# Phases of a state-space kernel from doubled 32-bit integers on VectorE, with the front stages of ScalarE and GpSimd in another order

## The edit

The fractions of the phases are no longer made from products. VectorE scales the fraction of one step by 2^32 into a 32-bit integer and doubles the run of steps by integer additions, which wrap at a turn, in three groups of rows (16, 16 and 32 pairs). ScalarE reads the integers and takes the factor 2^32 out in the scale of the sine; its 8 parts now hold 64 phases rather than 63. GpSimd makes no turns; it makes the exponents of chunks 1 to 7, seven in place of three, and ScalarE one activation for chunks 1 and 2 and one for chunks 3 to 7. The order on ScalarE, on GpSimd and in the first coefficients is another one. The integers lie in parts of x_t and dec.

```diff
 NPH = PH_RUN + MID + 1
+PH_ONE = PH_RUN + 1
 PH_FIRST = PH_RUN + 2
...
 ROUND = 1.5 * 2.0 ** 23
+TURN = 2.0 ** 32
 RSQRT_MAGIC = float(0x5F3759DF)
...
 PJ = NJ // PHASE_PARTS
-NRUN = NPH - PH_FIRST
 E1_BUFS = 4
 NEG_BUFS = 3
-FRAC_BUFS = 5
-DEC_EARLY, DEC_BATCH = 3, 6
+TURN_GROUPS = [(0, 2 * PJ), (2 * PJ, 4 * PJ), (4 * PJ, NJ)]
+DEC_FIRST, DEC_EARLY, DEC_BATCH = 1, 3, 8
 ROOT2 = float(np.sqrt(2.0))
...
         ea = ExitStack()
-        steps = sb("steps", [P, NPH + NDEC], stack=ea)
+        steps = sb("steps", [P, PH_FIRST + NDEC], stack=ea)
         cos_t = sb("cos_t", [P, NJ, NPH], stack=ea)
...
         sin_neg = [sb(f"sin_neg{n}", [P, CJ, MID], stack=ea) for n in range(NEG_BUFS)]
-        frac = [sb(f"frac{n}", [P, PJ, NRUN], stack=ea) for n in range(FRAC_BUFS)]
         c_all = sb("c_all", [P, 2, NJ, NC], stack=ea)
...
         frac_first = sb("frac_first", [P, NJ, PH_FIRST], stack=ea)
-        steps_i = sb("steps_i", [P, NPH + NDEC], I32, stack=ea)
+        steps_i = sb("steps_i", [P, PH_FIRST + NDEC], I32, stack=ea)
         pars = sb("pars", [P, 5, NJ], stack=ea)
-        small_names = ["dt", "em", "u", "ar", "em2", "aim2", "tnh", "sh", "q2", "xr", "xi", "t0", "t1"]
+        small_names = ["dt", "em", "u", "ar", "em2", "aim2", "tnh", "sh", "q2", "xr", "xi", "t0", "t1", "s1"]
         small = sb("small", [P, len(small_names), NJ], stack=ea)
...
         tab_re, tab_sum, tab_dif = (bank[n][:, :].rearrange("p (j l) -> p j l", l=L0) for n in (4, 5, 6))
-        whole = bank[7][:, 0:PJ * NRUN].rearrange("p (j n) -> p j n", n=NRUN)
+        turn_homes = [x_t[:, 4, 0:KVB, :], x_t[:, 5, 0:KVB, :], dec[:, NJ * 3 // 4:NJ, :]]
+        turns = [home.rearrange("p a b -> p (a b)").rearrange("p (w j) -> p w j", w=MID).bitcast(I32) for home in turn_homes]
...
         par_loaded = sem("par_loaded")
-        b_c_loaded = sem("b_c_loaded")
+        b_loaded = sem("b_loaded")
+        c_loaded = sem("c_loaded")
         raw_loaded = [sem(f"raw_loaded{n}") for n in range(SLOTS)]
...
         half_sine_ready = sem("half_sine_ready")
-        turns_ready = sem("turns_ready")
+        turns_doubled = sem("turns_doubled")
         exponents_ready = sem("exponents_ready")
...
             sp.dma_start(pars[:, 0:3, :], par[:, 0:3, :]).then_inc(par_loaded, 16)
-            sp.dma_start(pars[:, 3:5, :], par[:, 3:5, :]).then_inc(b_c_loaded, 16)
-            sp.dma_start(c_all[:, :, :, :], c_in).then_inc(b_c_loaded, 16)
+            sp.dma_start(pars[:, 3:5, :], par[:, 3:5, :]).then_inc(b_loaded, 16)
+            sp.dma_start(c_all[:, :, :, :], c_in).then_inc(c_loaded, 16)
...
-            for (a, n, step, base) in ((PH_E0, L0, L1, MID), (PH_RUN, MID + 1, 1, 0), (NPH, L1, 1, 0), (NPH + L1, L0, L1, 0)):
+            for (a, n, step, base) in ((PH_E0, L0, L1, MID), (PH_RUN, 2, 1, 0), (PH_FIRST, L1, 1, 0), (PH_FIRST + L1, L0, L1, 0)):
                 g.iota(steps_i[:, a:a + n], pattern=[[step, n]], base=base, channel_multiplier=0).then_inc(steps_counted, 1)
...
-            def turn_part(n):
-                js = slice(n * PJ, (n + 1) * PJ)
-                g.tensor_tensor(cos_t[:, js, PH_FIRST:NPH], bcast(sm["u"][:, js], 2, NRUN),
-                                bcast(steps[:, PH_FIRST:NPH], 1, PJ), ALU.mult).then_inc(turns_ready, 1)
-
             def exponents(c):
...
                 g.tensor_tensor(dec[:, js, :], bcast(sm["ar"][:, js], 2, L1),
-                                bcast(steps[:, NPH:NPH + L1], 1, k), ALU.mult).then_inc(exponents_ready, 1)
+                                bcast(steps[:, PH_FIRST:PH_FIRST + L1], 1, k), ALU.mult).then_inc(exponents_ready, 1)
...
             pool.wait_ge(steps_ready, 1)
-            pool.wait_ge(u_ready, 1)
-            pool.wait_ge(angle_ready, 1)
-            for n in range(PHASE_PARTS):
-                turn_part(n)
-            pool.wait_ge(b_c_loaded, 32)
+            pool.wait_ge(ar_ready, 1)
+            for c in range(DEC_FIRST, DEC_BATCH - 1):
+                exponents(c)
+            pool.wait_ge(c_loaded, 16)
             g.tensor_tensor(c_sum[:, :, :], c_all[:, 0, :, :], c_all[:, 1, :, :], ALU.add).then_inc(channels_summed, 1)
-            for c in range(DEC_EARLY, DEC_BATCH):
-                exponents(c)
-            for c in range(NCH):
+            powers(0)
+            exponents(DEC_BATCH - 1)
+            for c in range(1, NCH):
                 powers(c)
...
-            def phases(n, angle, js, cols):
-                act.wait_ge(angle_ready, n + 1)
+            def phases(n, angle, js, cols, turn):
                 a.activation(cos_t[:, js, cols], angle, ACT.Abs).then_inc(trig_ready, 1)
-                a.activation(sin_t[:, js, cols], angle, ACT.Sin, scale=-TURN_IN).then_inc(trig_ready, 1)
+                a.activation(sin_t[:, js, cols], angle, ACT.Sin, scale=-TURN_IN / turn).then_inc(trig_ready, 1)
                 act.wait_ge(trig_ready, 3 * n + 1)
-                a.activation(cos_t[:, js, cols], cos_t[:, js, cols], ACT.Sin, bias=half_pi[:, 0:1], scale=-TURN_IN)\
+                a.activation(cos_t[:, js, cols], cos_t[:, js, cols], ACT.Sin, bias=half_pi[:, 0:1], scale=-TURN_IN / turn)\
                  .then_inc(trig_ready, 1)
...
             def phase_part(n):
-                phases(n + 1, frac[n % FRAC_BUFS][:, :, :], slice(n * PJ, (n + 1) * PJ), slice(PH_FIRST, NPH))
+                js = slice(n * PJ, (n + 1) * PJ)
+                group = min(n // 2, len(TURN_GROUPS) - 1)
+                j0 = js.start - TURN_GROUPS[group][0]
+                act.wait_ge(turns_doubled, group + 1)
+                phases(n + 1, turns[group][:, :, j0:j0 + PJ].rearrange("p w j -> p j w"), js, slice(PH_ONE, NPH), TURN)
...
                 js = slice(CHUNKS[c0][0], sum(CHUNKS[c1 - 1]))
-                act.wait_ge(exponents_ready, c1 - c0)
+                act.wait_ge(exponents_ready, c1 - DEC_FIRST)
                 a.activation(dec[:, js, :], dec[:, js, :], ACT.Exp).then_inc(decay_ready, c1 - c0)
...
                 for j in range(j0, j0 + k):
-                    ins = a.activation(dec[:, j, :], steps[:, NPH:NPH + L1], ACT.Exp, scale=sm["ar"][:, j:j + 1])
+                    ins = a.activation(dec[:, j, :], steps[:, PH_FIRST:PH_FIRST + L1], ACT.Exp, scale=sm["ar"][:, j:j + 1])
                 ins.then_inc(decay_ready, 1)
...
-            for c in range(DEC_EARLY):
+            for c in range(DEC_FIRST):
                 decays(c)
-            phases(0, frac_first[:, :, :], slice(0, NJ), slice(0, PH_FIRST))
-            a.activation(sm["sh"], frac_first[:, :, PH_RUN + 1], ACT.Sin, scale=-0.5 * TURN_IN).then_inc(half_sine_ready, 1)
-            act.wait_ge(half_sine_ready, 1)
+            decays_at_once(DEC_FIRST, DEC_EARLY)
+            act.wait_ge(angle_ready, 1)
+            phases(0, frac_first[:, :, 0:PH_ONE], slice(0, NJ), slice(0, PH_ONE), 1.0)
+            a.activation(sm["s1"], frac_first[:, :, PH_ONE], ACT.Sin, scale=-TURN_IN).then_inc(half_sine_ready, 1)
+            a.activation(sm["sh"], frac_first[:, :, PH_ONE], ACT.Sin, scale=-0.5 * TURN_IN).then_inc(half_sine_ready, 1)
+            act.wait_ge(half_sine_ready, 2)
             a.activation(sm["q2"], sm["sh"], ACT.Square, scale=ROOT2).then_inc(half_sine_ready, 1)
...
             a.activation(rw_sum[:, :], bank[0][:, P:P + NE], ACT.Copy).then_inc(router_sum_kept, 1)
-            for n in range(2, PHASE_PARTS):
-                phase_part(n)
-                if n in (3, 5, 7):
-                    negate_sines(n // 2 + 1)
+            phase_part(2)
+            negate_sines(2)
+            negate_sines(3)
             decays_at_once(DEC_EARLY, DEC_BATCH)
-            decays(DEC_BATCH)
-            for c in range(NCH):
+            phase_part(3)
+            negate_sines(4)
+            phase_part(4)
+            negate_sines(5)
+            phase_part(5)
+            positions(0)
+            negate_sines(6)
+            positions(1)
+            phase_part(6)
+            positions(2)
+            negate_sines(7)
+            phase_part(7)
+            positions(3)
+            act.wait_ge(trig_ready, 3 * (PHASE_PARTS + 1))
+            for c in range(DEC_BATCH, NCH):
+                decays(c)
+                negate_sines(c)
+                positions(c - 4)
+            for c in range(NCH - 4, NCH):
                 positions(c)
-                if c + DEC_BATCH + 1 < NCH:
-                    decays(c + DEC_BATCH + 1)
-                if c + 5 < NCH:
-                    negate_sines(c + 5)
...
             dve.wait_ge(ar_ready, 1)
-            tt(dec_in[:, :, :], bcast(s["ar"], 2, L0), bcast(steps[:, NPH + L1:NPH + NDEC], 1, NJ), ALU.mult)\
+            tt(dec_in[:, :, :], bcast(s["ar"], 2, L0), bcast(steps[:, PH_FIRST + L1:PH_FIRST + NDEC], 1, NJ), ALU.mult)\
                 .then_inc(steps_ready, 1)
...
                 .then_inc(angle_ready, 1)
-
-            def fraction(n):
-
-                js = slice(n * PJ, (n + 1) * PJ)
-                dve.wait_ge(turns_ready, n + 1)
```

(36 more changed lines are left out.)

## The computation

```python
dt = jnp.exp(log_dt)                                   # (128,)
A = -jnp.exp(inv_A_real) + 1j * A_imag                 # (128, 64)
dtA = A * dt[:, None]
Cc = Bc[None] * Cc * (jnp.exp(dtA) - 1.0) / A          # Cc: (16, 128, 64), from x
V = jnp.exp(dtA[:, :, None] * jnp.arange(1024))        # decay times a phase
h = 2.0 * jnp.einsum('chn,hnl->chl', Cc, V).real       # (16, 128, 1024)
h = h + attention(layernorm(h))                        # 32 heads of 32, 8 groups, causal
h = h + mixture(layernorm(h))                          # router of 64 experts, top 8
```

## Where the time went without the edit

| | before |
|---|---|
| time, median of 3 (lowest to highest) | 186.1 us (185.01 to 186.6) |
| the profiled execution: span of its slowest core (6) | 184.1 us |
| spans of its cores | 181.5 to 184.1 us |
| PE busy | 149.1 us, 81% of the span |
| DVE busy | 136.1 us, 74% |
| POOL busy | 110.8 us, 60% |
| ACT busy | 95.5 us, 52% |
| mean granted TensorE clock of core 6 | 0.926 |

### Profiler output for the unedited kernel

How to read it: one execution, slowest core, us unless ns; L and a number is a source line. 1 busy time by engine, 2 the same in 40 slices (tenths; PEclk the granted TensorE clock), 3 DMA queues, 4 the chain that set the end, 5 groups by cost and what they waited for, 6 DMA issues and landing times.

```text
span 184.1 us, 3488 instructions; the slowest of 8 cores (181.5 to 184.1 us)
## 1 busy us (share of the span) xinstructions
PE 149.1 (81%) x1312; PEld 123.8 (67%) x1312; DVE 136.1 (74%) x280; ACT 95.5 (52%) x195; POOL 110.8 (60%) x108
## 2 busy tenths in 40 slices
PE   0074000999998889999999999999998999999982
PEld 0074000999998879999999997684436585888720
DVE  4799989989999547785446998664698866557572
ACT  5999959999952249374023552226506141020540
POOL 5499999299999905999619843424495258010100
PEclk9998555599999999999999999999999999999975
DMA  4987000000000000479834988608600000000023
GB/s 66 251 202 286 0 2 2 0 5 4 0 4 0 4 0 4 121 222 232 223 117 145 276 203 201 215 1 186 158 0 4 0 0 0 4 0 0 2 83 145
DMA packets 8736, 15.49 MB, mean 84 GB/s; under 512 B 3024, under 2 KB 4304, under 8 KB 8720
## 3 DMA queue, kind: packets, MB, share of 16 engines
q1 hardware_dynamic: 8720, 15.27, 30.7%
HBM read 11.08 MB, written 1.05 MB: 66 GB/s over the span
## 4 chain that ended last, share of the span: by engine, by line
PE 60%; POOL 12%; ACT 6%; issue 4%; DVE 4%; DVEq 0%; ACTq 0%; POOLq 0%
PE bank L1120 8%; PE bank L1269 4%; PE bank L1144 4%; PE bank L1145 4%; PE bank L1146 4%; PE bank L1112 4%; PE bank L1271 4%; PE bank L1270 4%; POOL e_im L470 3%; POOL e_re L465 3%; PE bank L1188 3%; POOL e_im L468 3%; POOL e_re L466 3%; PE bank L1090 3%; PE bank L1185 2%
## 5 line engine op out<-in xcount | busy, mean ns | idle before, releaser
L372 POOL TENSOR_TENSOR w_lo<-raw,w_hi 128x1024 fp32r<-128x1024 f32 x16 | 37.7, 2385 | 14.3 <-ACT w_hi L612 14.2
L1090 PE MATMUL bank<-g_re,e_re 64*128 64x128 f32 (+1 forms) x256 | 27.5, 289 | 18.3 <-DVE g_im L805 16.7
L1090 PEld LDWEIGHTS bank<-g_re,e_re 64*128 64x128 f32 x256 | 21.7, 201 | 18.9 <-issue 16.8
L1090 PE MATMUL bank<-g_im,e_im 64*128 64x128 f32 (+1 forms) x256 | 27.0, 285 | 0.0
L1090 PEld LDWEIGHTS bank<-g_im,e_im 64*128 64x128 f32 x256 | 21.7, 201 | 0.0
L823 DVE BATCH_NORM_STATS2 bst<-bank 128x6 f32<-128x512 f32 x20 | 12.8, 688 | 9.4 <-PE bank L1112 8.6
L612 ACT ACTIVATE w_hi<-raw 128x1024 fp32r<-128x1024 f32 x16 | 16.5, 1052 | 5.0 <-DMA raw<-w_q 5.0
L1144 PE MATMUL bank<-xt_hi,w_hi 128*128 128x256 f32 x64 | 18.6, 291 | 0.0
L500 POOL TENSOR_SCALAR_AFFINE_SELECT p_t<-p_t 128x1024 f32<-128x1024 f32 x8 | 8.8, 1094 | 16.3 <-ACT p_t L663 16.3
L1145 PE MATMUL bank<-xt_lo,w_hi 128*128 128x256 f32 x64 | 18.1, 283 | 0.0
L1146 PE MATMUL bank<-xt_hi,w_lo 128*128 128x256 f32 x64 | 18.1, 282 | 0.0
(11 more groups left out here) (184 smaller groups left out, 389.3 us busy)
## 6 DMA issues: line engine op xcount, KB each, us to landing
raw<-w_q SPq DMA_DIRECT2D x8, 512.0 KB, 5.8
raw<-w_out SPq DMA_DIRECT2D x8, 512.0 KB, 5.4
q_stack<-q_hi SPq DMA_DIRECT2D x16, 128.0 KB, 2.8
q_stack<-q_lo SPq DMA_DIRECT2D x8, 128.0 KB, 2.6
out<-h SPq DMA_DIRECT2D x4, 256.0 KB, 2.1
c_all<-c_in SPq DMA_DIRECT2D x1, 640.0 KB, 6.7
wkv<-w_kv SPq DMA_DIRECT2D x1, 512.0 KB, 8.3
bo_all<-bo SPq DMA_DIRECT2D x1, 512.0 KB, 6.4
```

The source lines that it names most:

```text
L372: ops.tensor_tensor(w_lo[:, n % KD, :], raw[n % SLOTS][:, :], w_hi[:, n % KD, :].bitcast(F32), ALU.subtract)\
L1090: ins = mm(bank[u * 2 + h][:, cols], e1[c % E1_BUFS][rows, i, :], gt[u][rows, cols], start=first, stop=not first, skip_group_check=True)
```

## Expected

GpSimd's powers were taken to bound the kernel up to about 66 us, and VectorE after the change; TensorE would end at 59.1 against 66.16, and 186.1 less 6.6 gave 179.5 us, range 176 to 183.5.

## On the chip

New time over old: 1.0488, so slower.

The changed kernel takes 195.25 us (median) against 186.35 us for the kernel before beside it: a ratio of 1.0488, 95% interval 1.0445 to 1.0532. It is slower, and the forecast 179.5 us lay 16 us away. One of the four runs of the changed kernel (212.71 us), and one of those with the reads in order and GpSimd's wait (205.48 us), fell in a slower state in which the cores of a die show a lower clock; the ratios leave these two out. The profiled execution has a span of 193.2 us on its slowest core; the cores spread from 189.7 to 193.2 us.

The account below looks back on a forecast made before the run.

Parts of the forecast that it names:

- the third group end, and the second chunk's coefficients start, at 28.1 us: VectorE: chunk 0's coefficients end at 24.5 us, then the third doubled group of turns, estimated at 3.6 us, ends at 28.1.
- GpSimd bound the stage: Up to about 66 us: GpSimd's powers, 11 chunks of about 3.65 us, feed TensorE, which ends at 66.16 us.
- its 8.03 us of turns and its 3.99 us wait for a decay would go: GpSimd: turns ahead of the powers and the fourth chunk's late start both removed, against four added exponents, 5.8 us.
- the first powers would start at about 14.6: GpSimd's first chunk: powers start at about 14.6 us, when ScalarE has the first phases, where they started at 20.9.
- the three groups of turns cost 2.6, 2.6 and 3.6 us: VectorE: doubled groups replace eight fractions of some 12 us, estimated from 0.69 us per 504-element operation and 0.2 per small one.
- VectorE's coefficients would set the end, TensorE 2.2 us behind them at 59.1: End of the stage: coefficients end near 56.9 us, formerly 61.8; TensorE ends at 59.1 against 66.16, 7 us off the path.
- ScalarE would be just ahead of what needs it: ScalarE ahead of powers 3 and 8, with two more 1.28 us table loads and larger decays; perhaps a microsecond lost.
- the strongest way to a slower kernel: VectorE's 32-bit additions or ScalarE's strided reads at four times the price: groups 35 us, time about 205; slower, chance 0.07.
- all behind the stage moves as one: After the stage: what follows hangs on TensorE's chain and moves up whole, 186.1 less 6.6 giving 179.5 us.
- the 6.6 forecast: Whole kernel: the gain taken off 186.1 us to reach 179.5 us.

## Looking back

### Why the prediction was wrong

I forecast 179.5 us; the changed kernel took 195.25 us, where the kernel before took 186.35.

The main cause: VectorE now makes the turns with operations that have both inputs in SBUF, or that convert from SBUF to SBUF, and such an operation waits for GpSimd's products. I had no term for this wait. On the path it made the third group of turns take 10.45 us, where I had summed 3.6 us from 0.69 us for 504 elements and 0.2 us for small ones. With GpSimd held back for the length of the group, and nothing else changed, the group took 4.18 us and the kernel 190.4 us in place of 195.25 (ratio to the kernel before 1.0232 in place of 1.0488). With one operand and the conversion's output moved to PSUM and GpSimd not held back it took 4.87 us and the kernel 189.75 us (1.0208). Either takes away over half of what the change lost.

The same wait is behind the rest of VectorE's delay. I had the third group end, and the second chunk's coefficients start, at 28.1 us; they started at 42.38, 14.3 us late. Of these 6.85 us are the third group's, 3.0 the first group's, and 4.45 those of VectorE's first phases, which now run beside GpSimd's exponents.

The Trainium skill says this on the page "SBUF — State Buffer", section "Who interferes with whom": an instruction of VectorE with two SBUF inputs contends with a GpSimd instruction that reads SBUF, and one with at most one SBUF input outside the two-port modes doesn't. The trace agrees in both halves: the same addition of 64 columns took 1.50 us beside GpSimd's exponents and 0.22 us with GpSimd idle, and the conversion into PSUM took 0.22 us while GpSimd ran. In the kernel that also has the two further changes below, the whole group ran beside GpSimd's products (26.31 to 31.18 us) and took 4.87 us as well.

Point by point:

- That GpSimd bound the stage, and that its 8.03 us of turns and its 3.99 us wait for a decay would go: right. The fourth chunk's powers started at 32.87, not 35.83.
- That the first powers would start at about 14.6, when ScalarE has the first phases: wrong by 5.6 us. They started at 20.21. GpSimd's exponents moved to 3.61 us, beside VectorE's first phases, whose operations went from 0.22 to 0.82 us up to 1.50 to 2.09 us, so that the first fractions came at 11.38 and not 6.93; then the first group of turns took 5.6 us where I had 2.6 (11.80 to 17.38). With GpSimd's exponents behind the first fractions, the step operand in PSUM and the reads in order, the first powers started at 15.99.
- That the three groups of turns cost 2.6, 2.6 and 3.6 us: this is the step that turned the forecast round. They cost 5.6, 2.3 and 10.45 us. The price of one operation was taken from rows in which one side was in PSUM, or GpSimd idle, and carried over to operations with two SBUF inputs beside a busy GpSimd. The second group, which met an idle GpSimd (15.6 to 20.2 us), cost about what was summed.
- That VectorE's coefficients would set the end, TensorE 2.2 us behind them at 59.1: wrong. TensorE ended at 76.48, 17.4 us late, and what it waited for last was ScalarE: its last four chunks ran back to back for 10.10 us from 66.39, when ScalarE had copied the banks out, behind its late decays. VectorE's late third group held both, since ScalarE too stood idle for it until 42.49.
- That ScalarE would be just ahead of what needs it: wrong. Its reads of the turns, one element every 64 or 128 bytes, take 1.06 us or a little more where 512 elements in order take 0.61 to 0.64; sixteen of them make some 7 us. Plain fp32 in the same order cost 1.07 us, so it is the order and not the integer. On top of the GpSimd wait, reading in order was worth only 1.4 us (190.4 to 188.99), since the decays and copies on ScalarE ahead of TensorE's last four chunks stayed as long as they were.
- That the strongest way to a slower kernel was slow integer additions or strided reads at four times the price, ending at 205 us: the additions were late, but not by their type. The same doublings in fp32, which leave the phases wrong, took 10.40 us and the kernel 195.15 us. The strided reads cost 1.7 times, not four. A slower kernel had a chance of 0.07, with this as its reason; the reason was another.
- That all behind the stage moves as one: right to about 1 us; it took 116.7 us after and 117.9 before.

With the operand in PSUM, the reads in order and GpSimd's exponents behind the first fractions, all together, the kernel took 183.62 us (0.9861 of before). Its phases come to the wrong rows, because ScalarE reads the integers in an order that isn't theirs, so this time shows what the costs are and is no kernel to use. So the order of the stages does carry a gain, 2.5 us against the 186.16 us of the kernel before beside it, of the 6.6 forecast. How much of the step from 189.75 to 183.62 us is the front's and how much the reading order's was not run apart. TensorE still ended 5.5 us behind the forecast 59.1, at 64.56. Of that, VectorE's second coefficients account for 3.1 (31.18 against 28.1, with six instructions more in each group); the rest is argued from that run's chain, in TensorE's low clock over its first chunks and the queue behind ScalarE, and no run took it away.

### What to carry to other kernels

Before work goes to VectorE beside a busy GpSimd, look where both inputs of each new operation lie: the price of a row with one side in PSUM holds only for another such row. When work is moved earlier on one engine, ask which engine it now runs beside; here a start of GpSimd's that is 3.5 us earlier cost 4.5 us in VectorE's first fractions. And a layout chosen so that the additions run over unbroken memory is paid for by the engine that reads it across.

### What the runs showed of the hardware

- An addition slipped in between GpSimd's products: in the changed kernel's third group the second to the fourth took 0.96, 0.90 and 1.06 us, about the length of one product (0.91 to 1.00), against 0.2 to 0.4 us undisturbed. The conversion from SBUF to SBUF did not: it waited through five products in a row, 4.63 us, and with GpSimd held back, and with ScalarE's reads in order, it also ended when GpSimd fell idle (32.95 and 32.90; 36.01 and 35.96). It isn't always so: in the first group the conversion, there of 16 columns, took 0.93 us and ended at 12.73, where one of GpSimd's exponents ended (12.71) and the next began. The Trainium skill, "SBUF — State Buffer", section "Who interferes with whom", puts `tensor_scalar` among the operations that can take both ports. Why it waited out a whole row of products in the third group, and not in the first, no run here separates.
- An output in PSUM doesn't spare an addition the wait: `bank<-small`, with both inputs in SBUF and the output in PSUM, took 1.50 us beside GpSimd's exponents against 0.22 with GpSimd idle.
- GpSimd pays too, but less: six exponents beside VectorE's first phases and first turns took 10.52 us, 1.75 each and 2.05 at most, and 1.45 each where VectorE's operations kept one side in PSUM (4.35 for three in the kernel before, 5.75 for four in the kernel with the three changes together).
- The exact 32-bit addition, which the trace shows as one over pairs of 16-bit halves, took as long as the fp32 one: 1.22 us for 1024 integers, 1.23 us for 1024 fp32.
- A read of ScalarE with a stride of 64 or 128 bytes took 1.06 us or a little more (up to 1.13) for 512 elements, 0.61 to 0.64 in order. The Trainium skill, "SBUF — State Buffer", section "Specifications (TRN2)", tells of lines of 16 bytes in SBUF and a penalty for each access to a new one. The trace agrees in kind, with 1.7 times the time.
